# Group-norm and attention kernel on eight cores: variance in one round about a pivot, q and k weights by group, moved value, x and tail work

## The chip, the cores and the metric

One Trainium2 chip, 8 cores, in two dies of four (cores 0 to 3 and 4 to 7). Each core computes two of the sixteen images by itself; nothing passes between cores. The metric is the device time of the slowest core in microseconds (us). The kernel before takes 221.31 us, the median of 3 runs (221.26 to 221.32). A trace covers one profiled execution.

## What is computed

For each image x of 256 channels by 1024 positions:

```
xn  = group_norm(x, 8 groups of 32 channels) * gn_scale + gn_bias
q, k, v = wq xn + bq, wk xn + bk, wv xn + bv      # 8 heads of 32 channels
out = x + wo (softmax(q^T k / sqrt(32)) v) + bo
```

Everything is float32. Products that have to be accurate are made of three matmuls on rounded and remaining parts (`SPLIT_TERMS`: high x high, low x high, high x low).

## The kernel before, in words

**Steps.** A core works through two bodies (its two images, b = 0 and 1) of 32 steps. A step T takes a tile of 128 keys against 512 queries of a group of four heads: TensorE makes the scores (line 995) in two pairs of PSUM banks, ScalarE their exponentials (line 554, two instructions of 128x1024), TensorE the products with the values (line 1008, one or two tiles at a time). The sums of the exponentials over the eight tiles of a section are collected in `acc_v` by VectorE (line 767), which takes a first pair of tiles over from GpSimd (`acc_g`, line 448, at tile 1 of each section, so at step 17 of the first body), and are turned into denominators by the job "sums" on TensorE (line 901) and by VectorE (lines 685 to 703: transposes, reciprocal, product, rounding, remainder).

**Jobs.** What else TensorE does in a body stands in lists written out by hand (`FIRST_JOBS`, `SECOND_JOBS`, lines 88 to 104): step, PSUM bank, job. TensorE fills a job behind the scores and values of its step. VectorE drains it at the start of its own next step, in the order of the list (loop at line 792), and only behind the drains come that step's statistics or x chunk (lines 804 to 814) and, last, its sum of a tile (line 815). A bank is filled again only when its former job was drained (`bank_free`, line 853), and every engine works in its program order. A probs tile is one of five buffers, so an exponential waits for what read the tile five steps before.

**The prologue.** `PROLOGUE` and `PROLOGUE_DRAINS` (lines 75 to 86) order the start. x arrives in four chunks of 128 channels by 512 positions (t channel tile, h half): two transfers on SP's queue (line 380, the halves h = 0) and two on ScalarE's (line 511, the halves h = 1), followed on SP by wq, wk, wv, wo, a small table and the second image (lines 383 to 385). VectorE makes the statistics of each chunk (line 585), in the order h outer, t inner, and aggregates them (line 591). The job "mean" (line 970) multiplies the channel means by a block matrix, VectorE takes deviation and spread from it (lines 742, 746), the job "var" (line 973) does the same for the spreads, VectorE adds epsilon (line 751), GpSimd raises to the power -0.5 (line 422), VectorE forms gain and offset in three dependent instructions (lines 596, 599, 601). Then ScalarE rounds x (line 493), VectorE scales it again and takes the remainder (lines 611, 620), and TensorE makes q and k (line 935). `warm_up` products (line 1016) fill TensorE's waits at the start.

**The branch.** Before each group of heads a bound on the scores is computed (job "bound", `decide`, lines 636 to 662). It sets a flag; TensorE, VectorE and SP read it from memory and branch (`row_maxima`, `load_shift`; `DECISIONS`: steps 15 and 29 of the first body). TensorE issues nothing of the next step before its branch. With these inputs no core goes into the costly side.

**The next image.** During the first body the second image gets its statistics (steps 1 to 3), the jobs mean and var (steps 3 and 4), gain and offset (step 6), and its four chunks are rounded by ScalarE at steps 11, 13, 16, 17 (`X_STEPS`, line 115) and split by VectorE one step later, at 12, 14, 17, 18 (lines 812 to 814). The job q at step 17 needs chunks 0 and 1, the job k of the other half at step 19 needs chunks 2 and 3 (line 934). `LATE_TILES` (line 112) holds back the sum of tile 18 by one step.

**The tail** (lines 1080 to 1087) makes the last half of wo's product for the two channel tiles, in the terms that need the rounded outputs first, for both tiles, and then the terms that need the remainder.

## Time and profile before

| | us |
|---|---|
| median of 3 runs | 221.31 (221.26 to 221.32) |
| the profiled execution's own time | 221.29 |
| its span, first to last instruction, slowest core | 219.5 |
| spans of the eight cores | 216.7 to 219.5 |
| busy in the span: TensorE, VectorE, ScalarE, GpSimd | 206.3, 170.3, 165.5, 58.2 |

The rows further down are of core 7, one of the slowest, unless they name another. Times are us from the start of the span. PE is TensorE's matmuls, PEld its weight loads, DVE VectorE, ACT ScalarE, POOL GpSimd, SP SyncE. In the timeline a row is one instruction, or several of one kind that follow each other, counted by x; brackets give the idle time before it and what ended it. TensorE's granted clock is shown as full by the profile in all slices of this core; the level it really works at is read off its matmuls: one of 512 columns follows the next after 0.43 us at the lower level (1.2 GHz) and after 0.23 us at the upper (2.4 GHz).

### The profile page before, as it was taken

How to read it: one execution, taken by the hardware profiler on the slowest of the kernel's cores; microseconds unless marked ns; L12 is line 12 of the kernel's file. 1: busy time of each engine (PE TensorE's matmuls, PEld its weight loads, DVE VectorE, ACT ScalarE, POOL GpSimd, SP SyncE). 2: the span in 40 equal slices, each digit the busy share in tenths (PEclk: the TensorE clock that was granted, in tenths of full speed). 3: DMA queues.
4: the chain of work that ended last, by engine and by line, in shares of the span. 5: the costliest groups of instructions: out<-in, count | busy, mean ns of one | idle time of the engine just before them, and what ended most of it. 6: DMA issues, size and time to landing. Idle time of an engine off the chain costs nothing.

```text
span 219.5 us, 3350 instructions; the slowest of 8 cores (216.7 to 219.5 us)
## 1 busy us (share of the span) xinstructions
PE 206.3 (94%) x1234; PEld 108.7 (50%) x1234; DVE 170.3 (78%) x217; ACT 165.5 (75%) x182; POOL 58.2 (27%) x30
## 2 busy tenths in 40 slices
PE   2799999999998999989999999999999999999991
PEld 2577866555323535546655455554554334345340
DVE  2586554898799999993999399988997599298662
ACT  2256596999899779986888879995779599676700
POOL 8517744130800080005200260008000800440000
PEclk9999999999999999999999999999999999999999
DMA  7924550333400032323000043330020200000022
GB/s 140 342 97 174 213 191 3 143 145 136 153 1 0 3 143 96 145 83 113 0 4 0 0 148 143 145 143 3 0 99 35 61 3 1 0 0 3 32 63 96
DMA packets 10260, 18.12 MB, mean 83 GB/s; under 512 B 1280, under 2 KB 2304, under 8 KB 10240
## 3 DMA queue, kind: packets, MB, share of 16 engines
q1 hardware_dynamic: 9808, 17.33, 22.6%
q10 hardware_dynamic: 432, 0.53, 0.7%
q8 instruction: 12, 0.20, 0.4%
q14 instruction: 8, 0.07, 0.1%
HBM read 3.18 MB, written 2.10 MB: 24 GB/s over the span
## 4 chain that ended last, share of the span: by engine, by line
PE 48%; DVE 7%; ACT 5%; issue 5%; DVEq 0%; ACTq 0%
PE st L995 17%; PE po L1008 15%; PE pj L836 6%; ACT probs L554 5%; PE pj L901 3%; PE pj L935 3%; DVE acc_v L767 2%; DVE xl L620 1%; PE po L901 1%; PE pj L1067 1%; DVE scaled L611 1%; DVE part_l L721 1%; DVE scratch L685 1%; DVE xs L708 0%; PE pj L995 0%
## 5 line engine op out<-in xcount | busy, mean ns | idle before, releaser
L554 ACT ACTIVATE probs<-st,neg_bound 128x1024 f32<-128x1024 f32 x124 | 131.8, 1117 | 27.1 <-PE st L995 24.2
L767 DVE TENSOR_TENSOR acc_v<-acc_v,probs 128x2048 f32<-128x2048 f32 x34 | 77.8, 2288 | 2.9 <-ACT probs L554 1.1
L995 PE MATMUL st<-qs,ks 128*128 128x512 f32 x244 | 75.6, 422 | 1.6 <-ACT probs L554 1.3
L448 POOL TENSOR_TENSOR acc_g<-probs 128x1024 f32<-128x1024 f32 x16 | 38.3, 2417 | 118.3 <-ACT probs L554 118.3
L1008 PE MATMUL po<-probs,v 128*32 128x512 f32 x512 | 63.4, 600 | 0.0
L995 PEld LDWEIGHTS st<-qs,ks 128*128 128x128 f32 x244 | 40.2, 188 | 41.5 <-ACT probs L554 30.5
L1008 PEld LDWEIGHTS po<-probs,v 128*32 128x32 f32 x512 | 12.5, 108 | 29.0 <-issue 27.5
L767 DVE TENSOR_TENSOR acc_v<-acc_g,probs 128x2048 f32<-128x2048 f32 x8 | 18.3, 2284 | 2.9 <-POOL acc_g L448 2.9
L721 DVE SCALAR_TENSOR_TENSOR part_l<-pj,vec,part_h 128x512 fp32r<-128x512 f32 x12 | 9.0, 746 | 7.3 <-ACT part_h L467 7.3
L685 DVE STREAM_TRANSPOSE scratch<-pj 128x512 f32<-128x512 f32 x7 | 5.0, 713 | 11.5 <-PE pj L901 11.5
L1016 PE MATMUL st<-group_mean 128*128 128x128 f32 x26 | 7.6, 455 | 5.7 <-DMA xs<-x 5.4
L585 DVE BATCH_NORM_STATS2 bn<-xs 128x6 f32<-128x512 f32 x8 | 5.0, 682 | 6.2 <-DMA xs<-x 4.8
L1016 PEld LDWEIGHTS st<-group_mean 128*128 128x128 f32 x26 | 6.1, 326 | 6.4 <-issue 4.2
L493 ACT ACTIVATE xh<-xs,gn 128x512 fp32r<-128x512 f32 x8 | 6.2, 815 | 3.6 <-DVE gn L601 3.6
L467 ACT ACTIVATE part_h<-pj,vec 128x512 fp32r<-128x512 f32 x12 | 8.3, 689 | 0.8 <-PE pj L935 0.8
L417 POOL MEMSET ks<- 128x4096 f32 x2 | 7.0, 3514 | 5.2 <-DVE xl L620 5.2
L483 ACT ACTIVATE squares<-part_h 128x512 bf16<-128x512 f32 x13 | 8.4, 646 | 0.0
L620 DVE TENSOR_TENSOR xl<-scaled,xh 128x512 fp32r<-128x512 f32 x8 | 7.6, 961 | 0.1
L708 DVE SCALAR_TENSOR_TENSOR xs<-pj,out_bias,xs 128x512 f32<-128x512 f32 x8 | 5.8, 745 | 2.1 <-PE pj L836 1.3
L901 PE MATMUL pj<-acc_v,ones 128*32 128x512 f32 x56 | 7.4, 599 | 0.0
L417 POOL MEMSET qs<- 128x4096 f32 x2 | 7.0, 3516 | 0.1
L506 ACT ACTIVATE v<-pj 128x512 f32<-128x512 f32 x8 | 4.8, 602 | 2.5 <-PE pj L836 2.5
(147 smaller groups left out, 208.5 us busy)
## 6 DMA issues: line engine op xcount, KB each, us to landing
qs<-part_h SPq DMA_DIRECT2D x16, 256.0 KB, 2.5
ks<-part_h SPq DMA_DIRECT2D x12, 256.0 KB, 2.5
qs<-part_l SPq DMA_DIRECT2D x8, 256.0 KB, 2.5
ks<-part_l SPq DMA_DIRECT2D x6, 256.0 KB, 2.5
out<-xs SPq DMA_DIRECT2D x3, 512.0 KB, 4.3
xs<-x SPq DMA_DIRECT2D x1, 1024.0 KB, 7.5
ks<-oh SPq DMA_DIRECT2D x4, 256.0 KB, 2.5
xs<-x SPq DMA_DIRECT2D x2, 256.0 KB, 4.6
```

The costliest lines, as they stand in the source:

```text
L417: nc.gpsimd.memset(rows[:, g, :, :].bitcast(F32), value).then_inc(rows_set, 1)
L448: nc.gpsimd.tensor_tensor(acc_g[:, hs, :], probs[:, (T - 1) % RING, hs, :], probs[:, T % RING, hs, :], ALU.add).then_inc(added_g, 1)
L483: nc.scalar.activation(squares[:, n % 2, :], high[:, HALF * h:HALF * h + HALF].bitcast(F32), ACT.Square).then_inc(squared, 1)
L554: nc.scalar.activation(probs[:, T % RING, 2 * h:2 * h + 2, :], score_pairs[pair_of_scores(2 * T + h)], ACT.Exp, bias=neg_bound[:, g:g + 1] ...
L620: nc.vector.tensor_tensor(xl[:, t, hs], scaled[:, i % 2, :], xh[:, t, hs].bitcast(F32), ALU.subtract).then_inc(x_split, 1)
L721: nc.vector.scalar_tensor_tensor(out=low[:, hs], in0=bank[:, :], scalar=vec[:, BQ + int(kind == "k"), g:g + 1], in1=high[:, hs].bitcast(F3 ...
L767: nc.vector.tensor_tensor(acc_v[:, :, :], before[:, :, :], probs[:, T % RING, :, :], ALU.add).then_inc(added_v, 1)
L836: ins = nc.tensor.matmul(bank, lhs(a, t), rhs(c, t), start=i == 0, stop=i == len(terms) - 1)
L901: ins = nc.tensor.matmul(bank[D * j:D * j + D, :], ones[:, :], tile[:, j, :], start=start, stop=stop)
L995: ins = nc.tensor.matmul(score_pairs[pair_of_scores(k)][:, j, :], ks[:, g, 2 * e + j, P * m:P * m + P], qs[:, g, 2 * e + j, HALF * h:HALF ...
L1008: ins = nc.tensor.matmul(po[S % 2][D * j:D * j + D, :], v[:, T // STEPS % 2, m, P * g + D * j:P * g + D * j + D], probs[:, T % RING, j, :] ...
L1016: nc.tensor.matmul(st[0][:, 0, 0:P], group_mean[:, :], group_mean[:, :], start=True, stop=True)
```

## The change

- **Variance about a pivot.** The job mean multiplies the block matrix by the statistics' first entry of the half h = 0 (`bn[:, :, 0, 1]`), which is there after three of the four statistics; that group value is only a pivot. The job var is now four float32 matmuls instead of one: of the deviations, of the spreads, of epsilon, and of the deviations with the negated block matrix. VectorE makes the variance in two small instructions with operands in PSUM, and two further ones prepare the offset; behind the power there are the offset of tile 0, the gain, the offset of tile 1, none waiting for another. The statistics go t outer, h inner.
- **Weights.** wq and wk are loaded, rounded and split by groups of 128 columns: the first halves of q and k, wv, the second halves of q and k, wo. The second halves are rounded and split behind the prologue's other work. VectorE takes both first halves' remainders behind the job var.
- **First products.** The products of q and k of the first half are interleaved by x chunk.
- **Values.** The third value job of the first image goes from step 1 to the end of the prologue, ahead of the branch; the job "bias" goes from there to step 1.
- **Next x.** VectorE splits the four chunks at its steps 16, 16, 17, 18; ScalarE's rounding stays at 11, 13, 16, 17. The job sums of section 1 goes from step 18 to 17, and tile 18 is no longer held back.
- **Tail.** Each channel tile's three terms are finished before the next tile's.

```diff
-    (6, ("bias",)),
+    (6, ("v", 2, 1)),
...
-    ("bias",),
...
-    (1, 6, ("v", 2, 0)), (2, 7, ("v", 3, 0)), (3, 6, ("q", 0, 1, 0)),
+    (1, 7, ("bias",)), (2, 7, ("v", 3, 0)), (3, 6, ("q", 0, 1, 0)),
...
-    (17, 6, ("q", 0, 0, 1)), (18, 7, ("sums", 2)), (19, 6, ("k", 1, 0, 1)), (20, 7, ("norm", "q", 0, 0, 1)),
+    (17, 6, ("q", 0, 0, 1)), (17, 7, ("sums", 2)), (19, 6, ("k", 1, 0, 1)), (20, 7, ("norm", "q", 0, 0, 1)),
...
-LATE_TILES = (18,)
+LATE_TILES = ()
...
+X_SPLIT_STEPS = (16, 16, 17, 18)
...
+WEIGHTS = [("q", 0), ("k", 0), "v", ("q", 1), ("k", 1)]
...
+BOUND_LINKS, GN_LINKS = 5, CT + 2
...
-            for n, w in (("q", wqT), ("k", wkT), ("v", wvT), ("o", woT)):
-                sp.dma_start(raw[n], w.rearrange("(t p) o -> p t o", p=P)).then_inc(w_loaded[n], 16)
+            for n, w, g in (("q", wqT, 0), ("k", wkT, 0), ("v", wvT, None), ("q", wqT, 1), ("k", wkT, 1), ("o", woT, None)):
+                columns = slice(0, C) if g is None else slice(P * g, P * g + P)
+                sp.dma_start(raw[n][:, :, columns], w.rearrange("(t p) o -> p t o", p=P)[:, :, columns])\
+                    .then_inc(w_loaded[n if g is None else (n, g)], 16)
...
-            def rstd(number):
-                pool.wait_ge(job_drained, number)
+            def rstd(b):
+                pool.wait_ge(var_ready, CT * (b + 1))
...
+            for piece in WEIGHTS[3:]:
+                round_weight(piece)
...
+                            act.wait_ge(job_filled, bd.number(("bias",)))
...
-                    if T == 0:
-                        copy_values(Before, ("v", 1, 1), Before.number(("v", 1, 1)) - 1)
+                    if T < 2:
+                        copy_values(Before, ("v", T + 1, 1), Before.number(("v", T + 1, 1)) - 1)
...
+            nc.vector.memset(eps[:, :], EPS).then_inc(constants, 1)
+            dve.wait_ge(constants, 2 + P // D)
+            nc.vector.tensor_scalar(minus_group_mean[:, :], group_mean[:, :], -1.0, None, ALU.mult).then_inc(constants, 1)
...
-                h, t = CHUNKS[i]
+                t, h = i // NH, i % NH
...
                 dve.wait_ge(rstd_ready, b + 1)
-                nc.vector.tensor_tensor(gn[:, GAIN, :], gn[:, RSTD, :], vec[:, GN_SCALE, :], ALU.mult)\
-                    .then_inc(gn_link, 1)
-                dve.wait_ge(gn_link, 1 + (CT + 3) * b + CT + 2)
-                nc.vector.tensor_tensor(gn[:, TMP, :], gn[:, MEAN, :], gn[:, GAIN, :], ALU.mult).then_inc(gn_link, 1)
-                dve.wait_ge(gn_link, 1 + (CT + 3) * (b + 1))
-                nc.vector.tensor_tensor(gn[:, OFFSET, :], vec[:, GN_BIAS, :], gn[:, TMP, :], ALU.subtract)\
-                    .then_inc(offset_ready, 1)
+                dve.wait_ge(gn_link, 1 + GN_LINKS * (b + 1))
+                for t in range(CT):
+                    nc.vector.scalar_tensor_tensor(out=gn[:, OFFSET, t:t + 1], in0=gn[:, TMP, t:t + 1],
+                                                   scalar=gn[:, RSTD, t:t + 1], in1=vec[:, GN_BIAS, t:t + 1],
+                                                   op0=ALU.mult, op1=ALU.add).then_inc(offset_ready, 1)
+                    if t == 0:
+                        nc.vector.tensor_tensor(gn[:, GAIN, :], gn[:, RSTD, :], vec[:, GN_SCALE, :], ALU.mult)\
+                            .then_inc(gain_ready, 1)
...
+                dve.wait_ge(gain_ready, b + 1)
+                dve.wait_ge(offset_ready, CT * b + t + 1)
...
+                    dve.wait_ge(gn_link, 1 + GN_LINKS * (bd.b + 1) + CT)
                     nc.vector.tensor_tensor(gn[:, DEV, :], mv[:, :, 0], bank[:, 0:CT], ALU.subtract).then_inc(gn_link, 1)
-                    dve.wait_ge(gn_link, 1 + (CT + 3) * (bd.b + 1) + CT + 1)
+                    dve.wait_ge(gn_link, 1 + GN_LINKS * (bd.b + 1) + CT + 1)
...
-                    nc.vector.tensor_scalar(gn[:, VAR, :], bank[:, 0:CT], EPS, None, ALU.add).then_inc(job_drained, 1)
+                    for t in range(CT):
+                        nc.vector.tensor_scalar(gn[:, VAR, t:t + 1], bank[:, t:t + 1], bank[:, 2 * CT + t:2 * CT + t + 1],
+                                                bank[:, CT + t:CT + t + 1], ALU.mult, ALU.add).then_inc(var_ready, 1)
+                    dve.wait_ge(job_drained, bd.drained(("mean",)))
+                    nc.vector.tensor_tensor(gn[:, DEV, :], bank[:, 2 * CT:3 * CT], gn[:, MEAN, :], ALU.subtract)\
+                        .then_inc(job_drained, 1)
+                    dve.wait_ge(job_drained, bd.drained(job))
+                    dve.wait_ge(vec_loaded, 16)
+                    nc.vector.tensor_tensor(gn[:, TMP, :], gn[:, DEV, :], vec[:, GN_SCALE, :], ALU.mult)\
+                        .then_inc(gn_link, 1)
...
-                if job == ("mean",):
-                    split_weight("q")
-                elif job == ("var",):
-                    split_weight("k")
-                    dve.wait_ge(vec_loaded, 16)
+                if job == ("var",):
+                    for piece in WEIGHTS[:2]:
+                        split_weight(piece)
...
+            for piece in WEIGHTS[3:]:
+                split_weight(piece)
...
-                        if s - 1 in X_STEPS:
-                            scale_x(bd.b + 1, X_STEPS.index(s - 1))
-                            split_x(bd.b + 1, X_STEPS.index(s - 1))
+                        for i in range(len(CHUNKS)):
+                            if s == X_SPLIT_STEPS[i]:
+                                scale_x(bd.b + 1, i)
+                                split_x(bd.b + 1, i)
...
+            def first_products(p):
+
+                parts_of = [(kind, wh[kind], wl[kind], banks[BANK[p + i]]) for i, kind in enumerate("qk")]
+                for i in range(len(parts_of)):
+                    bank_free(p + i)
+                done = {}
+
+                def product(i, a, c, t):
+                    kind, high, low, bank = parts_of[i]
+                    if a == 0 and c == 0:
+                        pe.wait_ge(weights_rounded, WEIGHTS.index((kind, 0)) + 1)
+                        pe.wait_ge(x_rounded, t + 1)
+                    elif a == 1:
+                        pe.wait_ge(weights_split, WEIGHTS.index((kind, 0)) + 1)
+                    else:
+                        pe.wait_ge(x_split, t + 1)
+                    done[i] = done.get(i, 0) + 1
+                    return nc.tensor.matmul(bank[:, :], (high, low)[a][:, t, 0:P], (xh, xl)[c][:, t, 0:HALF],
+                                            start=done[i] == 1, stop=done[i] == len(SPLIT_TERMS) * CT)
+
+                for i in range(2):
+                    product(i, 0, 0, 0)
+                    product(i, 1, 0, 0)
+                product(0, 0, 0, 1)
+                product(0, 1, 0, 1)
+                product(0, 0, 1, 0)
+                product(1, 0, 0, 1)
+                product(0, 0, 1, 1).then_inc(job_filled, 1)
+                product(1, 1, 0, 1)
+                product(1, 0, 1, 0)
+                product(1, 0, 1, 1).then_inc(job_filled, 1)
 
             def first_scores(e):
...
-                        for e in range(2):
-                            value_tile(pj[1], 1, e)
+                        for i in range(1, 3):
+                            for e in range(2):
+                                value_tile(pj[i % 2], i, e)
...
-                    pe.wait_ge(gn_link, 1 + (CT + 3) * (bd.b + 1) + CT)
-                    ins = nc.tensor.matmul(bank[:, 0:CT], group_mean[:, :], mv[:, :, 0], start=True, stop=True)
+                    pe.wait_ge(stats_link, len(CHUNKS) * (bd.b + 2) - 1)
+                    ins = nc.tensor.matmul(bank[:, 0:CT], group_mean[:, :], bn[:, :, 0, 1], start=True, stop=True)
                 elif job[0] == "var":
                     pe.wait_ge(spread_ready, CT * (bd.b + 2))
-                    ins = nc.tensor.matmul(bank[:, 0:CT], group_mean[:, :], gn[:, SPREAD, :], start=True, stop=True)
+                    pe.wait_ge(constants, 3 + P // D)
+                    nc.tensor.matmul(bank[:, 0:CT], group_mean[:, :], gn[:, DEV, :], start=True, stop=True)
+                    nc.tensor.matmul(bank[:, CT:2 * CT], group_mean[:, :], gn[:, SPREAD, :], start=True, stop=False)
+                    nc.tensor.matmul(bank[:, CT:2 * CT], group_mean[:, :], eps[:, :], start=False, stop=True)
+                    ins = nc.tensor.matmul(bank[:, 2 * CT:3 * CT], minus_group_mean[:, :], gn[:, DEV, :],
+                                           start=True, stop=True)
                 elif job[0] == "bias":
...
-                fill(Before, job, p, int(job == ("v", 0, 1)))
+                if job == ("q", 0, 0, 1):
+                    first_products(p)
+                elif job != ("k", 0, 0, 1):
+                    fill(Before, job, p, int(job == ("v", 0, 1)))
...
             pe.wait_ge(o_rounded, ALL_SECTIONS)
             for t in range(CT):
                 out_terms(pj[t][:, :], t, 1, hs, SPLIT_TERMS[:2])
-            pe.wait_ge(o_split, ALL_SECTIONS)
-            for t in range(CT):
+                pe.wait_ge(o_split, ALL_SECTIONS)
                 out_terms(pj[t][:, :], t, 1, hs, SPLIT_TERMS[2:]).then_inc(job_filled, 1)
```

## Rows read from the trace of the kernel before

**Rows 1.** Timeline of the start, core 7.
```profile
7.17 1.88 DVE L585 BATCH_NORM_STATS2 bn<-xs 128x6 f32<-128x512 f32 x3 [2.38 <-DMA xs<-x]
...
9.41 0.59 PE L970 MATMUL pj<-mv,group_mean 128*128 128x2 f32 x2 [0.37 <-DVE mv L591]
...
10.64 0.58 PE L973 MATMUL pj<-gn,group_mean 128*128 128x2 f32 x2
...
11.26 0.16 DVE L751 TENSOR_SCALAR gn<-pj 128x2 f32<-128x2 f32 x1
...
12.70 0.16 DVE L596 TENSOR_TENSOR gn<-gn,vec 128x2 f32<-128x2 f32 x1 [0.68 <-POOL gn L422]
...
13.28 2.93 ACT L493 ACTIVATE xh<-xs,gn 128x512 fp32r<-128x512 f32 x4 [3.63 <-DVE gn L601]
...
14.24 1.41 PE L935 MATMUL st<-xh,wqh 128*128 128x512 f32 x2
...
18.83 0.62 PE L935 MATMUL st<-xl,wkh 128*128 128x512 f32 x2
```

**Rows 2.** Timeline of the first steps, core 7.
```profile
27.21 2.12 ACT L554 ACTIVATE probs<-st,neg_bound 128x1024 f32<-128x1024 f32 x2 [1.20 <-SPq L368]
...
27.52 0.95 PE L979 MATMUL pj<-vec,probs 128*128 128x1 f32 x8
...
41.32 0.38 PE L973 MATMUL pj<-gn,group_mean 128*128 128x2 f32 x2
...
42.31 2.12 ACT L554 ACTIVATE probs<-st,neg_bound 128x1024 f32<-128x1024 f32 x2 [0.49 <-PE st L995]
```

**Rows 3.** TensorE's timeline of the middle, core 7.
```profile
69.75 1.07 PE L1008 MATMUL po<-probs,v 128*32 128x512 f32 x8
71.55 1.17 PE L995 MATMUL st<-qs,ks 128*128 128x512 f32 x4 [0.73 <-ACT probs L554]
...
83.64 0.63 PE L935 MATMUL pj<-xl,wkh 128*128 128x512 f32 x2
84.11 1.25 PE L995 MATMUL st<-qs,ks 128*128 128x512 f32 x4
...
94.61 0.73 PE L935 MATMUL pj<-xh,wqh 128*128 128x512 f32 x2 [0.69 <-DVE part_l L721]
```

**Rows 4.** VectorE's timeline of the middle, core 7.
```profile
69.87 0.14 DVE L655 TENSOR_SCALAR loose<-running 1x1 int32<-1x1 f32 x1
...
71.38 4.68 DVE L767 TENSOR_TENSOR acc_v<-acc_v,probs 128x2048 f32<-128x2048 f32 x2
...
76.55 2.86 DVE L620 TENSOR_TENSOR xl<-scaled,xh 128x512 fp32r<-128x512 f32 x1
...
79.99 1.95 DVE L611 TENSOR_SCALAR scaled<-xs,gn 128x512 f32<-128x512 f32 x1
...
82.58 0.71 DVE L685 STREAM_TRANSPOSE scratch<-pj 128x512 f32<-128x512 f32 x1
...
86.15 0.74 DVE L721 SCALAR_TENSOR_TENSOR part_l<-pj,vec,part_h 128x512 fp32r<-128x512 f32 x1
```

**Rows 5.** Line 511, ScalarE's two x transfers, issue to landing.
```profile
DMA to landing us min/median/max: 3.5/4.8/6.2
```

**Rows 6.** Line 620, its eight instructions, durations in ns.
```profile
L620 DVE TENSOR_TENSOR xl<-scaled,xh x8: 686/691/2857, 14.2 to 82.0; 128x512 fp32r<-128x512 f32 x8
```

**Rows 7.** Line 611, its eight instructions, durations in ns.
```profile
L611 DVE TENSOR_SCALAR scaled<-xs,gn x8: 541/542/1946, 13.3 to 80.0; 128x512 f32<-128x512 f32 x8
```

**Rows 8.** GpSimd's timeline of the middle, core 7.
```profile
76.46 5.19 POOL L448 TENSOR_TENSOR acc_g<-probs 128x1024 f32<-128x1024 f32 x2 [17.18 <-ACT probs L554]
```

**Rows 9.** Timeline of the end, core 7.
```profile
213.15 0.69 DVE L703 TENSOR_TENSOR xl<-scratch,xh 128x512 fp32r<-128x512 f32 x1
...
214.64 1.41 DVE L708 SCALAR_TENSOR_TENSOR xs<-pj,out_bias,xs 128x512 f32<-128x512 f32 x2 [0.79 <-PE pj L1067]
```

**Rows 10.** TensorE's timeline of core 1 at the start.
```profile
10.25 0.38 PE L970 MATMUL pj<-mv,group_mean 128*128 128x2 f32 x2 [0.25 <-DVE mv L591]
```

50 lines of the change are left out of this document (28 added, 22 removed).

## The prediction

> **What bounds the kernel now.** I read the timeline of the start first, because the change is mostly there, then the timelines of TensorE and VectorE in the middle, where x and sums move, then the end. Until the first exponential one chain runs through all engines: statistics, group mean, spread, variance, power, gain and offset, rounded x at 13.28, the first product at 14.24 [rows 1]. The first exponential starts at 27.21 [rows 2], and from there to the span's end of 219.5 pass 192.3 us in which every transfer is long there. What shortens or lengthens the start therefore moves the end one to one. Behind it ScalarE and TensorE wait for each other in turn: at 42.31 an exponential had waited 0.49 for its scores [rows 2]. From 71.55 TensorE runs without a gap of its own but for one: it waits 0.69 at 94.61 for VectorE to empty a bank [rows 3]. VectorE in turn is never idle in this stretch, so its order decides when it empties something [rows 4]. Its 2.86 and 1.95 at 76.55 and 79.99 are not work: the same instructions take less elsewhere, and I come back to them.
>
> **Start: mean and statistics.** The last three statistics take 1.88 from 7.17, when the second of SP's transfers is there [rows 1]. ScalarE's earlier transfer had landed 3.5 after its issue, near 4.3 [rows 5], so in the new order its chunk is done in VectorE's idle time: the statistics end 0.63 earlier. The mean's matmul, 0.59 long, and the wait around it leave the path between aggregate and deviation, but the warm-ups issued at the last chunk stand ahead of it in TensorE's order, so I count only the 0.6, not 0.6 twice. On cores whose second chunk comes closer to the first the warm-ups end later and I count 0.3.
>
> **Start: variance.** The job var has one float32 matmul now, two passes: 0.58 cold, 0.38 at the upper clock [rows 1, 2]. It gets four, eight passes. The row like it is the job bias, eight passes in 0.95 at the upper clock [rows 2], so 0.12 a pass. At the lower clock six more passes cost between 6 x 0.12 = 0.7 and 3 x 0.58 = 1.7; I take 1.2, between them, as weight loads overlap in part. The Trainium skill, TensorE: Matmul & The Clock Gate, section LDWEIGHTS, has a weight load at columns over 1.2 GHz, which would make six passes of 128 columns 0.64 by an estimate from that page; the sum goes by the rows. The second of the two variance instructions adds 0.1. Gain and offset took 0.58 from 12.70 to 13.28 in three dependent instructions [rows 1]; two that don't wait for each other take 0.3 less. Behind the variance VectorE does two small instructions and two half remainders, about 1.15, where 1.28 passed to 12.70 before; they hide beside the power, and would cost up to 0.6 if GpSimd holds VectorE up. Sum: -0.6 + 1.2 + 0.1 - 0.3 - 0.1 = +0.3 on this core, +0.6 where the mean saves less.
>
> **Start: weights and products.** Half transfers make the first two pieces land no later. Two more issues on SP delay the table and the second image by 1 us; the latter is not read before 30. The interleaved order takes away the 0.2 in which TensorE waited for the second chunk behind the first product; q is full later, but k, which holds up the next jobs, is not. SP's copies of q move back by less than 1 us ahead of first scores that the bound holds up anyway. The second halves' rounding and remainders hide in ScalarE's and VectorE's waits for the bound and the branch; a half pair is a remainder's size, 0.69 [rows 6], on each engine, and that is the price without the cover. Prologue in all: +0.2, with bounds of -0.9 and +1.1.
>
> **Values and bias.** The third value job, twelve short products, and bias (0.95 [rows 2]) change places around the branch. The step after them waits for the first exponentials, not for TensorE: 0. The bank bias uses is empty long before; at worst a 0.5 shows, by half of bias.
>
> **Second image's variance.** The same six passes at step 4, at the upper clock: bias's eight take 0.95, var's two some 0.22 up to the next weight load, so +0.73. The next scores stand behind it, and the exponential at 42.31 waited for those [rows 2]: it is on the path. Bounds: 0.3 if half is absorbed, 0.9. The pivot's later wait is long fulfilled.
>
> **Next x and sums.** This is the large term. VectorE's x chunk is a scaling of 0.54 and a remainder of 0.69 [rows 6, 7], 1.23 together. Chunk 0 leaves the time before the branch flag. The flag, set at 70.01, comes 1.2 earlier; TensorE, held until 71.55 though its values ended at 70.82 [rows 3, 4], starts about 0.76 earlier (so -0.76, nothing if a branch takes its time behind the values). VectorE's sums of tiles 13 and 14 end at 76.06 [rows 4]; without chunks 0 and 1 at 73.6. It then does both, to 76.05, as late as ever. Now GpSimd. Its two additions from 76.46 [rows 8] are what stretches VectorE: the remainder of chunk 2 lost 2.86 - 0.69 = 2.17, the scaling of chunk 3 lost 1.95 - 0.54 = 1.41. Instructions that read PSUM went undisturbed. One that asks while the other engine has begun waits until it has ended, and they took turns: addition, remainder, addition, scaling. With exponentials 0.76 earlier, GpSimd asks at 75.7, while VectorE is in chunk 1's remainder, and VectorE asks for chunk 2's scaling only at 75.97. So I take the turns as: addition from 76.05 (one is (5.19 - 0.69) / 2 = 2.25) to 78.3, scaling to 78.85, addition to 81.1, remainder to 81.8. The Trainium skill, SBUF: State Buffer, section Who interferes with whom, says that whichever starts first holds the shared ports for a whole instruction and the other blocks; by it alone either could be next. Then, at VectorE's step 18, come the drains first: q's (0.74) to 82.5, and now sums of section 1 with its normalization, 3.57 from 82.58 to 86.15 [rows 4], to 86.1. Only then chunk 3, to 87.3. Before, chunk 3 stood ahead of them. The job k at step 19 needs chunk 3 for its last matmul; the scores behind it began at 84.11 [rows 3] and now begin near 87.55. That is +3.4 with the 0.76 and the moved sums in it, TensorE's other work up to there being the same. Against it VectorE is ahead of TensorE afterwards, and the wait of 0.69 at 94.61 goes. Net +2.7. Tile 18's sum is not late next: its reader is steps away.
>
> **Tail.** Between the remainder's end at 213.84 and the last two residuals from 214.64 [rows 9] tile 0 is finished two matmuls earlier, of 0.23: -0.3, since VectorE's two residuals follow each other and the last transfer follows the second. At worst 0, if the second is bound by its own matmuls.
>
> **Sum:** 0.2 + 0 + 0.73 + 2.7 - 0.3 = +3.3 on the profiled execution's 221.29, which lies 0.02 from the median: 224.6. This case's own range is 223.4 to 225.8.
>
> **Rivals.** *VectorE gets its scaling in first.* If chunk 2's scaling goes ahead of the waiting addition, the turns stay as they were and its remainder ends at 79.4; then 0.74, 3.57 and 1.23 give 84.9, the scores 85.15: +1.0 - 0.69 = +0.3, in all 222.2. For it: only 0.3 us lie between the two requests; against: GpSimd's is the earlier.
>
> *The clock is up when the products begin (faster).* TensorE made the products from 14.24 at 0.43 each until shortly before 18.83, where two take 0.62 [rows 1]; at the upper level those 4.2 us are 2.1. On core 1, after warm-ups without a pause, the mean took 0.38 [rows 10], the time of the upper level, and it fell back over a pause before the power. With the longer var job hardly a pause is left before the products, if eight short passes are activity enough. The Trainium skill, TensorE: Matmul & The Clock Gate, Part 1, says that sustained activity lifts the clock and a pause drops it, which this core's rows agree with; on the others warm-ups of the same kind lifted nothing. With the rival above it gives 222.2 - 2.1 = 220.1; it decides once the start gains more than 0.9. With my main case it gives 222.5.
>
> *No collision.* If VectorE's chunk 2 is done before GpSimd asks, chunk 3 ends at 83.4 and scores begin at 83.65: -0.46 - 0.69 = -1.15, in all 220.8. Against it: 1.2 us of chunk 2 lie behind 75.97, and GpSimd can hardly be later than 76.46.
>
> *Gains and losses cancel.* The second case with a prologue at its lower bound, or half the clock's gain: 221.3.
>
> **Numbers.** Main case 0.42 (224.6); VectorE first 0.23 (222.2); clock 0.15 (220.1); no collision 0.10 (220.8); cancel 0.10 (221.3). About 0.2% is what a measurement here can tell from no change. Faster 0.25, same 0.10, slower 0.65. The range of 220.6 to 225.6 leaves out most of the clock case and the main case's upper end.
>
> **What would show it.** In the profile after: var as four matmuls with eight passes; at step 17 of the first body a scaling (line of `scale_x`) and a remainder each stretched to over 2 us; chunk 3 after the transposes of sums; TensorE idle at step 19 for some 3 us, put down to the remainder of x; no wait before q at step 23. I am wrong if the step 19 wait is under 1 us (turns), if the flag does not come earlier, or if products run at 0.23 from the first.

## The result, and the profile after

The kernel after takes 227.0 us, the median of 4 runs (226.66 to 229.74), against 221.28 (220.96 to 221.32, 4 runs) for the kernel before beside it: a ratio of 1.029, with a 95% interval of 1.021 to 1.037. It is slower by 5.7 us. The forecast had the direction (slower, 0.65) and a size of 224.6, and its range ended at 225.6: too low by 2.4 at its centre. The highest of the four, 229.74, is one core's doing: its span was 227.9, those of the other seven 221.9 to 224.6. Ratios and intervals, here and below, leave out a few slower runs in which some cores showed a lower granted clock; the times are medians of all runs, except where one run alone is given.

The profiled execution took 226.66; its core 2 has the longest span, 224.9, and the eight spans go from 223.3 to 224.9. The rows are of this core unless they name another.

**A ledger of steps.** To place the loss I compared, step by step, when each step's first exponential starts, counted from the first exponential of the same core. Here and in all tables below the number is the lateness against core 7 of the kernel before; "last" is step 63. The first exponential itself hardly moved: its mean over the eight cores is 26.93 before and 26.83 after. Behind the last one the cores' spans end 12.04 later before and 11.91 after, again the mean of eight.

```
step          1      5     16     19     20     21     24   last
after      +1.30  +1.97  +1.23  +1.68  +4.99  +6.47  +5.55  +5.68
predicted    0    +0.73  -0.03    -    +4.17  +4.17  +3.48  +3.48
```

(The second line is the forecast's terms put at the steps where it had them: 0.73 for the variance, -0.76 for the flag, then 84.11 to 87.55, which is +3.44 with the flag in it, and the wait of 0.69 gone.)

So three stretches carry it: step 1 (1.3, forecast 0), the second image's variance at step 4 (0.67, forecast 0.73), and steps 16 to 24 (3.6, forecast 2.7). Now the stretches one by one.

**The start.** Timeline of the variance job and what follows; it answers to [rows 1].

```profile
10.64 0.59 PE L1043 MATMUL pj<-gn,group_mean 128*128 128x2 f32 x2
...
11.94 0.57 PE L1046 MATMUL pj<-gn,minus_group_mean 128*128 128x2 f32 x2
...
12.54 0.48 DVE L778 TENSOR_SCALAR gn<-pj 128x1 f32<-128x1 f32 x2 [1.89 <-PE pj L1046]
...
14.25 1.52 ACT L509 ACTIVATE xh<-xs,gn 128x512 fp32r<-128x512 f32 x2 [4.85 <-DVE gn L624]
```

The four matmuls are eight passes, 0.21 apart: from the start of the first to the start of the fourth matmul 1.30, which is what the six new passes cost (forecast 1.2). The variance starts at 12.54 instead of 11.26, the rounded x at 14.25 instead of 13.28, and the mean of the eight cores moves by 0.14 only (13.48 to 13.62). Between the two lies what the start saved elsewhere, and what single cores differ by in the landing of x.

**The first scores and step 1.** TensorE and ScalarE on core 7 of the kernel after, so that it stands beside [rows 2].

```profile
24.14 0.41 PE L1035 MATMUL pj<-by_head,ones 128*128 128x64 f32 x2
...
25.72 1.16 PE L909 MATMUL st<-qs,ks 128*128 128x512 f32 x4 [1.18 <-issue]
26.54 2.12 ACT L573 ACTIVATE probs<-st,neg_bound 128x1024 f32<-128x1024 f32 x2 [1.23 <-PE st L909]
26.72 0.40 PE L872 MATMUL pj<-wvh,xh 128*128 128x256 f32 x2
...
29.31 0.40 PE L872 MATMUL pj<-wvl,xh 128*128 128x256 f32 x2
29.55 1.08 PE L1069 MATMUL st<-qs,ks 128*128 128x512 f32 x4
30.21 2.12 ACT L573 ACTIVATE probs<-st,neg_bound 128x1024 f32<-128x1024 f32 x2 [1.06 <-PE st L1069]
```

The same stretch in the kernel before, on its core 7:

```profile
25.10 1.17 PE L841 MATMUL st<-qs,ks 128*128 128x512 f32 x4
26.10 0.40 PE L836 MATMUL pj<-wvh,xh 128*128 128x256 f32 x2
...
28.38 0.73 PE L995 MATMUL st<-qs,ks 128*128 128x512 f32 x2
...
29.70 2.13 ACT L554 ACTIVATE probs<-st,neg_bound 128x1024 f32<-128x1024 f32 x2
```

The first exponential waits for TensorE now (it waited for SP's branch in [rows 2]), here and on four other cores, and that of step 1 does on all eight, here for 1.06. Two things meet. The scores of tile 0 come 1.2 after the bound's matmuls, with nothing between: they wait for the copies of k. And twelve pairs of value matmuls from 26.72, each 0.236 behind the one before, stand ahead of the scores of tile 1 at 29.55.

SyncE's queue on the same core shows why k's copies are late:

```profile
18.84 1.26 SPq L348 DMA_DIRECT2D qs<-part_h  x2
20.15 0.60 SPq L356 DMA_DIRECT2D qs<-part_l  x1
20.79 1.61 SPq L348 DMA_DIRECT2D ks<-oh  x2
22.44 0.60 SPq L356 DMA_DIRECT2D ks<-ol  x1
```

The last of these in the kernel before:

```profile
21.41 0.59 SPq L343 DMA_DIRECT2D ks<-ol  x1
```

Its issue has moved from 21.41 to 22.44. In the interleaved order q is full later, and k's copies stand behind q's in the queue. The copy also takes longer to land, 3.2 after its issue where it was 2.7: it is there at 25.63 and was there at 24.10. On all eight cores of the kernel after, the scores start 0.09 after this landing, so it is what they wait for; before, they started 0.3 to 1.2 after it. The longer landing is not the interleaving's, as it stays with the start undone (below): 3.7 on the mean of the cores, against 2.6 in the kernel before. What makes it longer no run separates.

**The middle.** VectorE, GpSimd and TensorE from step 17 to step 20; it answers to [rows 3, 4, 8].

```profile
77.97 5.11 POOL L463 TENSOR_TENSOR acc_g<-probs 128x1024 f32<-128x1024 f32 x2 [16.44 <-ACT probs L573]
...
78.24 2.61 DVE L635 TENSOR_SCALAR scaled<-xs,gn 128x512 f32<-128x512 f32 x1
...
80.88 2.75 DVE L644 TENSOR_TENSOR xl<-scaled,xh 128x512 fp32r<-128x512 f32 x1
...
81.78 1.92 PE L1082 MATMUL po<-probs,v 128*32 128x512 f32 x16
...
84.22 0.70 DVE L710 STREAM_TRANSPOSE scratch<-pj 128x512 f32<-128x512 f32 x1
...
87.78 0.54 DVE L635 TENSOR_SCALAR scaled<-xs,gn 128x512 f32<-128x512 f32 x1
88.36 0.69 DVE L644 TENSOR_TENSOR xl<-scaled,xh 128x512 fp32r<-128x512 f32 x1
...
89.10 0.50 PE L1004 MATMUL pj<-xl,wkh 128*128 128x512 f32 x1 [3.10 <-DVE xl L644]
89.44 1.43 PE L1069 MATMUL st<-qs,ks 128*128 128x512 f32 x4
...
90.81 3.18 PE L1082 MATMUL po<-probs,v 128*32 128x512 f32 x16
```

Each step of this is the forecast's: GpSimd's addition holds off first chunk 2's scaling (2.61 for 0.54), then its remainder (2.75 for 0.69); the drains and the sums' normalization go first; chunk 3 is done at 89.05; TensorE waits 3.10 for it at step 19. What the forecast did not have is the last row. Sixteen value matmuls take 3.18, where the same group at 81.78 took 1.92. The granted clock says why; the columns are the stretch, TensorE's busy time with the number of its instructions, the granted clock, DMA share and GB/s:

```profile
84.00:88.00 4.00, 2.00 (x9) 1.00 0.18 66
88.00:92.00 4.00, 2.90 (x13) 0.75 0.10 37
92.00:96.00 4.00, 4.00 (x25) 0.83 0.43 161
```

Behind the idle stretch the clock is at its lower level (1.2 GHz) for part of the next 8 us. All eight cores show this wait (3.10 or 3.11) and a granted clock of 0.57 to 0.76 from 88 to 92. In the ledger it shows as the 1.48 between steps 20 and 21, where a core that keeps its clock gains 0.1 (start undone, below).

### The profile page after: what moved, and what is told of

It reads as the page before. It is cut to its first block, busy times and chain, and to the rows that moved or that the text cites. A ratio compares the mean times of both kernels' runs of the same rounds, so it can differ in the third digit from the quotient of the medians.

```text
span 224.9 us, 3402 instructions; the slowest of 8 cores (223.3 to 224.9 us)
## 1 busy us (share of the span) xinstructions
PE 209.4 (93%) x1246; PEld 110.3 (49%) x1246; DVE 174.0 (77%) x227; ACT 165.8 (74%) x184; POOL 55.7 (25%) x30
## 3 DMA queue, kind: packets, MB, share of 16 engines
HBM read 3.18 MB, written 2.10 MB: 23 GB/s over the span
## 4 chain that ended last, share of the span: by engine, by line
PE 73%; DVE 9%; ACT 7%; issue 6%; DMA 3%; POOL 0%; DVEq 0%; ACTq 0%; POOLq 0%
PE st L1069 23%; PE po L1082 20%; PE pj L872 9%; ACT probs L573 7%; PE pj L1004 6%; PE pj L970 4%; DVE acc_v L802 3%; DMA xs<-x 3%; DVE scaled L635 2%; PE st L892 2%; PE st L1090 2%; PE po L1004 1%; PE po L970 1%; PE pj L1144 1%; DVE xs L733 1%
## 5 line engine op out<-in xcount | busy, mean ns | idle before, releaser
L573 ACT ACTIVATE probs<-st,neg_bound 128x1024 f32<-128x1024 f32 x124 | 131.7, 1116 | 30.3 <-PE st L1069 28.2
L1082 PE MATMUL po<-probs,v 128*32 128x512 f32 x512 | 64.7, 611 | 0.0
L1004 PE MATMUL pj<-xl,wkh 128*128 128x512 f32 x12 | 4.0, 404 | 3.1 <-DVE xl L644 3.1
```

What stands on the lines that cost most here:

```text
L573: nc.scalar.activation(probs[:, T % RING, 2 * h:2 * h + 2, :], score_pairs[pair_of_scores(2 * T + h)], ACT.Exp, bias=neg_bound[:, g:g + 1] ...
L1004: ins = nc.tensor.matmul(bank[:, :], w[a][:, t, P * g:P * g + P], (xh, xl)[c][:, t, HALF * h:HALF * h + HALF], start=i == 0 and t == 0, st ...
L1082: ins = nc.tensor.matmul(po[S % 2][D * j:D * j + D, :], v[:, T // STEPS % 2, m, P * g + D * j:P * g + D * j + D], probs[:, T % RING, j, :] ...
```

## The experiments

**Middle undone, middle alone.** First, is the middle what it seems, and do the parts add? One kernel is the kernel after with the middle of before, the other the kernel before with the middle of after.

```diff
-X_SPLIT_STEPS = (16, 16, 17, 18)
+X_SPLIT_STEPS = (12, 14, 17, 18)
...
-LATE_TILES = ()
+LATE_TILES = (18,)
...
-    (17, 6, ("q", 0, 0, 1)), (17, 7, ("sums", 2)),
+    (17, 6, ("q", 0, 0, 1)), (18, 7, ("sums", 2)),
```

> The changed kernel with the middle as before: x chunks split at steps 12, 14, 17, 18, sums of section 1 at step 18, tile 18 late. Theory A (the loss sits where the two traces part, counted from the first exponential: +1.3 at step 1, +0.67 at step 5, -0.76 at step 16, +5.25 over steps 17 to 21, -0.92 at step 24): the middle's three terms go, 227.0 - 3.6 = 223.4 us. Theory B (the changed start, var job and transfers slow all that follows, the middle is a symptom): at most 1 us goes, 226 or more.

> The kernel before with the middle's edits alone. Theory A: 221.3 + 3.6 = 224.9 us, and TensorE waits about 3 us for the remainder of x at step 19. Theory B (the middle hurts only behind the changed start): under 222.5.

Undone: 223.37 (ratio 1.009, 1.006 to 1.012). Alone, the reverse of this diff in the kernel before: 225.22 (1.018, 1.016 to 1.021). Both within 0.4 of what was expected. They leave 2.3 and take 4.2, where the whole change takes 5.7; which core loses the clock differs from kernel to kernel, so the slowest core's parts don't add exactly. In the ledger the undone one stays flat behind step 5, here on its core 7; its slowest, core 0, is at +2.71 from step 1, for a reason that the runs on the values show:

```
step                     1      5     16     19     20     21     24   last
middle undone (core 7) +1.18  +1.85  +1.80  +1.80  +1.79  +1.79  +1.80  +1.77
middle alone (core 4)    0      0    -0.72  +0.07  +3.86  +6.19  +5.28  +5.34
```

The middle alone shows a second form of the loss. Cores 4 and 6 wait 3.10 and 3.11 at step 19; the other six have no such wait. On these six GpSimd's addition starts while chunk 1 is still being split; this is core 1, VectorE, GpSimd and TensorE:

```profile
74.66 5.12 POOL L449 TENSOR_TENSOR acc_g<-probs 128x1024 f32<-128x1024 f32 x2 [16.45 <-ACT probs L555]
...
74.66 2.88 DVE L621 TENSOR_TENSOR xl<-scaled,xh 128x512 fp32r<-128x512 f32 x1
77.47 2.58 DVE L612 TENSOR_SCALAR scaled<-xs,gn 128x512 f32<-128x512 f32 x1
...
77.60 0.52 PE L937 MATMUL pj<-xl,wqh 128*128 128x512 f32 x1 [2.55 <-DVE xl L621]
...
78.06 1.94 PE L903 MATMUL pj<-acc_v,ones 128*32 128x512 f32 x8
```

The collision takes chunk 1's remainder, the job q at step 17 waits 2.55, and the matmuls behind that wait are slow as well (eight in 1.94; eight of this kind took 1.07 at 78.81 in the kernel after). The clock fell on five of the six. Which two instructions of VectorE are stretched is a matter of some tenths of a us; two are on every core of this kernel. The last step is 3.0 to 3.1 late on three of the six and 2.58 on core 2, which kept its clock; on cores 0 and 1, 3.84 and 4.03 late, the granted clock was also 0.81 from 98 to 105.

**Sums back at step 18.** The kernel after with the job sums at step 18 alone; chunks at 16 to 18 and no late tile, as in the change.

```diff
-    (17, 6, ("q", 0, 0, 1)), (17, 7, ("sums", 2)),
+    (17, 6, ("q", 0, 0, 1)), (18, 7, ("sums", 2)),
```

> The changed kernel with the job sums of section 1 back at step 18, so that VectorE takes chunk 3 ahead of it; the collision with GpSimd stays. If the order is what costs: the 3.1 us wait at step 19 falls below 0.5, the clock stays up, total near 222.7. If the two blocked instructions cost by themselves: the wait stays above 2 us, total above 225.

224.77 in one run, where 222.7 was expected. The step 19 wait is gone, as chunk 3 ends at 85.1 instead of 89.0, but the ledger reads +1.59 at step 21 and +4.46 at step 22. TensorE at step 21, core 5:

```profile
91.60 0.74 PE L1004 MATMUL pj<-xh,wkh 128*128 128x512 f32 x2 [1.98 <-DVE part_l L746]
...
92.71 1.05 PE L1004 MATMUL pj<-xl,wkh 128*128 128x512 f32 x2
93.56 1.91 PE L1069 MATMUL st<-qs,ks 128*128 128x512 f32 x4
```

The wait came back two steps later, as one for a bank that VectorE empties too late, with slow matmuls behind it again (scores in 1.91 against 1.20), on six of the eight cores. From step 16 on the net is +2.84, where the whole middle costs +4.45. So the sums' place decides where the wait is and holds about a third of it; the rest comes from VectorE being late, and the next run asks what makes it late.

**GpSimd waits.** The kernel after, with GpSimd's addition of step 17 held until chunk 2's remainder is written, so that no scaling and remainder of chunk 2 can be stretched.

```diff
                     if m == GPS_TILES - 1:
+                        if T == 17:
+                            pool.wait_ge(x_split, len(CHUNKS) + 3)
                         for h in range(2):
```

> The changed kernel with GpSimd's two additions of step 17 behind the remainder of chunk 2; nothing else moved, sums stays ahead of chunk 3. If the collision is needed for the loss: scaling and remainder of chunk 2 take 0.54 and 0.69, the wait at step 19 falls from 3.1 to under 1 us, total near 223.5. If the order alone does it: wait 2.5 or more, total 226.

222.74 in one run, 4.3 faster than the kernel after and better than the 223.5 expected. VectorE and TensorE of core 5:

```profile
78.98 0.54 DVE L637 TENSOR_SCALAR scaled<-xs,gn 128x512 f32<-128x512 f32 x1
...
79.56 0.69 DVE L646 TENSOR_TENSOR xl<-scaled,xh 128x512 fp32r<-128x512 f32 x1
80.33 4.74 POOL L465 TENSOR_TENSOR acc_g<-probs 128x1024 f32<-128x1024 f32 x2 [18.04 <-DVE xl L646]
...
84.18 1.17 DVE L728 CAST oh<-scratch 128x512 fp32r<-128x512 f32 x1
...
87.32 0.50 PE L1006 MATMUL pj<-xl,wkh 128*128 128x512 f32 x1 [0.57 <-ACT probs L575]
```

Scaling and remainder are back at 0.54 and 0.69, the stretch that is left is 1.17 - 0.43 = 0.74 of a cast, and TensorE waits 0.57 in place of 3.10. The clock falls behind it on no core. From step 16 (+2.62) to the end (+2.93) the middle costs 0.31: with the stretch go the wait and the slow matmuls behind it. (This core was later than most at step 1, +2.72: its clock had fallen at the start.)

**The idle time filled.** The wait kept, but TensorE kept busy in it, by fourteen matmuls into a bank that the next job clears.

```diff
+                                if (bd.b, job, t) == (0, ("k", 1, 0, 1), CT - 1):
+                                    bank_free(bd.base + [j for _, _, j in bd.jobs].index(("norm", "q", 0, 0, 1)))
+                                    for _ in range(14):
+                                        nc.tensor.matmul(banks[7][:, :], wh["v"][:, 0, 0:P], xh[:, 0, HALF:N],
+                                                         start=True, stop=True)
                                 pe.wait_ge(x_split, chunks + t + 1)
```

> The kernel after, with fourteen matmuls without a use put ahead of TensorE's wait for chunk 3 of the next x at step 19 (a value weight on the part of xh that is there), so that TensorE isn't idle for 3.1 us. Theory: the late chunk costs two things, the wait (about 3.1 us) and a lower granted clock in the 4 to 6 us behind it (values at 3.18 against 1.92 for the group, steps 20 to 21 from +4.99 to +6.47). With the idle time filled the wait stays as long in all, the clock stays up, and the second part, about 1.5, doesn't come: 225.5, step 21 no later than +5.2 on the step 1 scale. Rival (the clock is no matter here, the slow values come from a late operand): nothing comes back, 227.0, or the fillers' own time is added, 227.3.

226.27 (1.022, 1.019 to 1.026). The mechanism is there: on core 4, +3.11 at step 19, +6.44 at 20 and +6.33 at 21, so nothing is added behind the wait: the rise from step 16 to 21 is 3.67, where it was 5.24. The time gave back 0.7 and not 1.5, since the slowest core was late from step 1 on (+2.72). Its clock had fallen at the start, which the next runs explain, so I made this test again below on a kernel whose start is in order.

**Values, first products, both.** Three kernels undo the start: value and bias jobs as before; first products job after job; both.

```diff
-    (6, ("v", 2, 1)),
+    (6, ("bias",)),
...
-    (1, 7, ("bias",)),
+    (1, 6, ("v", 2, 0)),
```

```diff
-                if job == ("q", 0, 0, 1):
-                    first_products(p)
-                elif job != ("k", 0, 0, 1):
-                    fill(Before, job, p, int(job == ("v", 0, 1)))
+                fill(Before, job, p, int(job == ("v", 0, 1)))
```

> The kernel after, with the value jobs and the bias job where they were before (bias ahead of step 0's end, job (v,2,0) in step 1, one value job ahead of scores 1). Theory: the first scores are late, so the second exponential waits for TensorE (1.06), and twelve value matmuls of 1.4 us stand ahead of scores 1, where six stood before; with six, step 1 starts about 0.7 earlier, at +0.6 instead of +1.3, and the end follows: 226.3. Rival (value matmuls lie beside the first exponential's 1.9 and cost nothing, step 1 is late through the late scores alone): step 1 stays at +1.3 and the time at 227.0.

> The kernel after, with the first q and k products job after job as before, not interleaved by groups. Theory: in the interleaved order q's second half is full later, SP's copies of k stand behind those of q in its queue (k high at 20.8, low at 22.4), and the first scores start at 25.7, behind the bound; in the old order the copies go about 1 us earlier, the scores lie ahead of the bound again, the first exponential is released by SP's branch as before, and values and scores 1 are done by then: step 1 at +0.2 or less in place of +1.3, first exponential within 0.3 of the kernel after, 225.8. Rival (step 1 is late through the value jobs ahead of it, whatever the copies do): step 1 at +1.0 or more, 226.9.

> The kernel after, with both the values and the first products as before. Theory: the step 1 term is gone altogether (0 to +0.2), what stays of the start is the first exponential's own time and the second image's variance (+0.7 at step 5), and the middle's +3.8: 225.7. Rival (the weights' arrival by groups of wq and wk needs the interleaved order): the first exponential is later by 0.5 to 1, 226.4.

Times 227.26 (1.026, 1.023 to 1.029), 226.77 (1.027, 1.025 to 1.029) and 226.10 (1.022, 1.019 to 1.025). The lateness at step 1 tells them apart better, mean and single cores:

```
kernel                    first exponential   step 1 late, mean (cores 0 to 7)
before                          26.93          0.00
after                           26.83          1.37 (1.58 1.63 1.30 1.17 1.36 1.26 1.48 1.18)
values undone                   26.94          1.04 (0.66 0.64 2.21 2.21 0.64 0.67 0.63 0.67)
first products undone           26.94          0.96 (0.94 1.29 0.95 0.84 0.88 0.97 0.78 1.01)
both undone                     27.07          0.07 (0.24 -0.01 0.23 -0.01 -0.01 0.00 -0.01 0.13)
```

With the value jobs back, six cores drop to 0.65, the theory's 0.6; the time missed its 226.3 by 1.0, through the other two. With the first products back, the first exponential waits for SP's branch again on all eight cores, but step 1 stays 0.96 late: my theory of 0.2 missed, and its rival, that the value jobs stand in the way whatever the copies do, came close. Both together remove it. So each alone leaves 0.65 or 0.96. The interleaved order brings the first exponential nothing: 26.83 against 26.94 is less than the cores differ among themselves.

Cores 2 and 3 of the run with values undone, at +2.21, are the fallen clock once more. TensorE of core 3:

```profile
26.18 1.46 PE L910 MATMUL st<-qs,ks 128*128 128x512 f32 x4 [1.90 <-DVE ol L747]
27.44 0.63 PE L873 MATMUL pj<-wvh,xh 128*128 128x256 f32 x2
27.87 0.63 PE L873 MATMUL pj<-wvh,xl 128*128 128x256 f32 x2
```

Its value matmuls come 0.43 a pair, where core 0 makes them 0.24 apart, and the granted clock from 28 to 32 is 0.71 against 1.00 there. TensorE had idled 1.90 and 1.81 on these two cores, 1.25 to 1.39 on the others. The length of this one stretch does not decide it: at the same place 1.35 to 1.38 idle dropped the clock on core 6 of the kernel with the middle undone and on cores 0 and 2 of the filled one, and 1.65 left it on core 0 of the kernel in which GpSimd waits. So the slowest core of this kernel, core 3, gained nothing, and the filled run's late core 4 shows the same at the start: 2.11 idle, then 0.43 a pair. The profile of the kernel after has no core of this kind.

**The tail, the middle mended, the start and middle undone.** Four kernels for parts by themselves: the tail's order in the kernel before; the same with chunks at 14, 14, 17 and 18; the tail with the middle of after and GpSimd waiting; and the kernel after with start and middle undone, which leaves the variance, the weights by groups and the tail.

```diff
-            pe.wait_ge(o_split, ALL_SECTIONS)
-            for t in range(CT):
+                pe.wait_ge(o_split, ALL_SECTIONS)
```

The chunks' steps, in the second of them (the last is the two undoings above together):

```diff
+X_SPLIT_STEPS = (14, 14, 17, 18)
```

> The kernel before with the tail's order of products alone (the wait for the last section's split inside the loop, so each half of the output is finished by itself). Theory: TensorE's last products of the first half end earlier and the first half's output addition and its DMA with them; the ledger of the kernel after shows the stretch behind the last exponential about 0.5 shorter than before, so 220.5 (-0.5). Rival (the shorter end there has another cause, such as the later value sums; by itself the order gives the 0.79 us wait back only in part): 220.9 to 221.1, no change that can be told.

> The kernel before with the tail's order, and the next x split at steps 14, 14, 17 and 18 (sums and scores as before). Theory: what gains at step 16 in the kernel after (-0.76) is that chunks 0 and 1 are not split at step 12, ahead of the flag's way; with them at 14 the gain is there, and the wait of 3.1 us is not, as chunks 2 and 3 lie as before: 221.0 - 0.76 - 0.5 = 219.8. Rival (chunks at 14 stand beside GpSimd's addition and hold the exponential's bound up there, or the gain belongs to step 16 alone): 220.5 or more.

> The kernel before with the middle of the kernel after (next x at 16, 16, 17 and 18, sums at 17, no late tile), GpSimd's addition of step 17 waiting for chunk 2's remainder, and the tail's order. Theory: with the turns between VectorE and GpSimd gone the middle is worth -0.76 at step 16 and about +1.0 behind it, as on the kernel after with the same wait (+0.3 in all from step 16 on), and the tail -0.5: 220.8. Rival (the middle is a loss by its later chunks even without the turns): 222 or more.

> The kernel after with value and bias jobs, first products and the whole middle as before: what is left of the change is the variance in one round, wq and wk loaded by groups, and the tail. Theory: the new variance job of the second image costs 0.7 at step 5, the prologue's first exponential is where it was (mean of the cores 26.8 and 26.9), the tail gives 0.5: 221.2, within 0.3 of before. Rival (the prologue gains over 0.5 once the first products stand in their old order): 220.6 or less; rival (the prologue loses): 222 or more.

```
kernel                                       time    ratio    95% interval
tail alone                                  220.89   0.9989   0.998 to 0.9998
tail, chunks at 14, 14, 17, 18              221.16   1.000    0.999 to 1.001
tail, middle of after, GpSimd waits         220.93   0.999    0.998 to 1.0001
after, start and middle undone              221.91   1.0032   1.0021 to 1.0044
```

The tail is worth 0.1, not 0.5: the first residual starts 7.56 after the last step's first exponential instead of 7.77, the second 8.26 instead of 8.44. The last kernel's ledger shows the variance's 0.67 at step 5 again and 0.64 at the end; its time is 0.9 over before, 0.7 more than expected, so the prologue gains nothing that would pay for the longer variance.

The chunks at 14 gave -0.74 at step 16, as expected, but lost it by step 24 (+0.28), so the rival held; the wait that is 0.69 in [rows 3] is 1.48 there. VectorE has 1.23 more to do behind the flag, and passes it on to TensorE one round later. The middle of after with GpSimd waiting ends at -0.11, and its time is within 0.2 of the 220.8 expected: the chunks at 16 to 18 and the sums at 17 cost nothing once the stretches are gone, and gain nothing either.

**Three last runs.** GpSimd's wait with chunks at 14, the filled wait with start undone, and GpSimd's wait alone (chunks as before); the first and the last with the tail. The edits are those shown above.

> The kernel before with the tail's order, the next x at steps 14, 14, 17 and 18, and GpSimd's addition of step 17 waiting until chunk 2's remainder is written. Theory: at 14 the flag gains 0.74 at step 16, but VectorE's queue behind it ends no earlier (run with chunks at 14: second value wait grew from 0.69 to 1.48 at step 23, part_l), since the remainder is stretched from 0.69 to 2.77; with GpSimd waiting VectorE gets some 2 us back and that wait goes: -0.74 - 0.69 - 0.25 (tail) = 219.4. Rival (the stretch only moves on to chunk 3 and the next part_l, as it does for the cast in the earlier run with the wait): 220.7 or more.

> The kernel after with value jobs and first products as before, and fourteen matmuls without a use in the wait of step 19. In the run without them (226.1, ratio 1.0221) two cores waited 3.11 at a kept clock and reached step 21 at +3.8, the others fell to 0.5 and reached it at +6.4. Theory of the clock: all cores are at +3.9 at step 21, the slowest core is 2 to 2.5 faster, ratio 1.011 to 1.013. Rival (the fall is chance of the core, or the fillers only change places with it): 1.020 or more.

> The kernel before with the tail's order and GpSimd's addition of step 17 waiting for chunk 2's remainder, the chunks where they were. Theory: VectorE's remainder and scaling are no longer stretched (2.86 and 1.95 against 0.69 and 0.54, some 3.5 us), later ones are in part, and TensorE's waits at steps 18 and 23 (0.69) shrink: 220.2. Rival (the turns cost nothing in the order of before, as other work covers them): 220.7 to 221, as with the tail alone.

The clock first. The filled kernel takes 224.31, ratio 1.013 (1.011 to 1.016), against 1.022 without the fillers: the fallen clock alone is worth 0.9%, some 2 us of the time. The run without fillers holds the comparison within one kernel, since two of its eight cores kept the clock. Core 0 and core 4, both with the same wait:

```profile
87.41 0.50 PE L1004 MATMUL pj<-xl,wkh 128*128 128x512 f32 x1 [3.11 <-DVE xl L645]
87.74 1.09 PE L1069 MATMUL st<-qs,ks 128*128 128x512 f32 x4
88.76 1.92 PE L1082 MATMUL po<-probs,v 128*32 128x512 f32 x16
```

```profile
88.04 0.79 PE L1004 MATMUL pj<-xl,wkh 128*128 128x512 f32 x1 [3.11 <-DVE xl L645]
88.63 1.91 PE L1069 MATMUL st<-qs,ks 128*128 128x512 f32 x4
90.47 3.64 PE L1082 MATMUL po<-probs,v 128*32 128x512 f32 x16
```

```
step                              16     19     20     21     24   last
start undone, core 0 (kept)     +0.14  +0.61  +3.92  +3.81  +2.89  +2.93
start undone, core 4 (fallen)   -0.07  +0.38  +4.18  +6.40  +5.49  +5.62
start undone, filled, core 1    +0.56  +1.04  +4.35  +4.24  +3.33  +3.40
```

Their spans are 221.0 and 224.7. With the fillers the rise from step 16 to 21 is 3.68, core 0's 3.67, and no longer 6.47; all eight cores of that run had their sixteen value matmuls in 1.92 or 1.93. The profiles of four kernels have this wait unfilled on every core (after, values undone, first products undone, start undone), 32 waits of 3.10 to 3.13. Five cores kept the clock and rose by 3.66 to 3.69; it fell on 27, of which 24 rose by 5.05 to 5.38 and three by 6.30 to 6.47. So a fall costs 1.4 to 1.7, and on three cores 2.6 to 2.8.

GpSimd's wait, on the other hand, gives nothing in the order of before: 221.42 (1.0001, 0.999 to 1.001) alone and 221.82 (1.001, 1.0001 to 1.003) with the chunks at 14. Both rivals held in that nothing was gained; the second one's range, 220.7 to 221, was itself 0.4 too low, with the kernel before at 221.37 beside it. One stretch moved to chunk 3; this is VectorE and GpSimd of the kernel with the wait alone, core 2:

```profile
78.27 4.90 POOL L450 TENSOR_TENSOR acc_g<-probs 128x1024 f32<-128x1024 f32 x2 [18.04 <-DVE xl L622]
...
79.68 0.75 DVE L723 SCALAR_TENSOR_TENSOR part_l<-pj,vec,part_h 128x512 fp32r<-128x512 f32 x1 [1.49 <-ACT part_h L469]
...
80.97 2.75 DVE L622 TENSOR_TENSOR xl<-scaled,xh 128x512 fp32r<-128x512 f32 x1
```

In the change's order VectorE spends the time of GpSimd's addition on drains and sums, most of which go undisturbed, and chunk 3 comes after it. There the wait pays. In the order of before chunk 3 lies beside the addition, so one of the chunks is stretched in any case; and for most of the time won VectorE stands idle, 1.49, until ScalarE has drained q, so that chunk 3 is done no earlier after the first exponential than before (55.6 against 55.5). No version tried beats the kernel before by more than a measurement can tell; the tail alone, 0.1%, is the best.

## Why the prediction was right in direction and wrong in size

Two steps failed: the step behind the moved value jobs and k's late copies, put at 0, cost 1.3 to 1.4, and TensorE's clock behind the wait of step 19, left out of the sum, cost 1.6.

**Statistics, variance, gain.** Predicted +0.2 for the prologue, with 1.2 for the variance's passes. The six passes measured 1.3, and the first exponential's mean over the cores moved by -0.10. The passes were right; the prologue's sum, 0.3 too high, can't be told apart from the spread of the cores (25.5 to 28.2 in the kernel before).

**Values and bias: the step that failed in kind.** "The step after them waits for the first exponentials, not for TensorE: 0". It waits for TensorE: 1.37 on the mean of eight cores. The forecast priced the place of the jobs and not their lengths: between the scores of tile 0 and tile 1 there were six pairs of value matmuls and bias, 1.42 + 0.86 = 2.28 on core 7, and now there are twelve pairs, 2.83. That is 0.55 more. The scores of tile 0 are late by 0.62 (25.10 to 25.72), the first exponential is 0.67 earlier on this core (27.21 to 26.54), and the scores of tile 1 had 0.66 to spare (28.38, for an exponential at 29.70 that follows its scores by 0.66). 0.55 + 0.62 + 0.67 - 0.66 = 1.18, as measured there. The bound of "at worst a 0.5" had only half of bias in it.

**First products and SP's queue.** "SP's copies of q move back by less than 1 us ahead of first scores that the bound holds up anyway". The shift of q's copies was right (0.67, 18.17 to 18.84), and its cover was not: it was the last of k's copies, issued 1.03 later and landed 1.5 later, that the scores waited for, and on five of eight cores the first exponential no longer waited for SP's branch but for these scores. The cover was named but never compared with the landing, and that the landing itself would take longer was not in the forecast. Undone alone, this term is worth 0.4 of the 1.37, the values alone 0.7 on the six cores that kept the clock, the two together 1.3.

**Second image's variance.** +0.67 measured, +0.73 predicted. Right.

**Next x and sums.** Flag and start: -0.74 measured in the middle alone's and chunks-at-14's ledgers, -0.76 predicted. Turns: both stretches where the forecast had them (scaling 2.61, remainder 2.75). Chunk 3 behind the sums, a wait of 3.10 at step 19 where "some 3 us" was forecast; the scores behind the job k come 3.07 later than before, beyond what steps 1 and 5 had added (89.44 - 27.50 - 1.97 against 84.11 - 27.21), 3.44 forecast. The wait at step 23 is gone: -0.92 in the ledger, forecast -0.69. **Mis-sized by one omission:** TensorE's clock. The forecast's term ended with TensorE going on as before; it went on at the lower level (1.2 GHz) for a while, which cost 1.6 on core 2 (a rise of 5.24 from step 16 to 21, against 3.67 at a kept clock) and 2.8 on core 4 of the kernel with the start undone. The forecast had used the clock only as a rival in which it comes up, never as what a long idle stretch takes away. The Trainium skill, TensorE: Matmul & The Clock Gate, Part 1, says that an idle TensorE goes back to half rate; the traces agree on 27 of the 32 cores with this wait; five kept it.

**Tail.** -0.3 predicted; the second residual moved by -0.18, the mean spans by -0.1, and the time of the tail alone by -0.13 beside its own kernel before (220.89 and 221.02). Right sign, too large.

**The sum.** +3.3 predicted, +5.4 in the profiled spans (219.5 to 224.9). Step 1 accounts for 1.3 of the difference and the middle for 0.8 (1.6 for the clock less 0.8 for terms that came out smaller). The four rivals all lay lower: VectorE did not get its scaling in first, the clock did not come up (the products on core 7 still follow each other after 0.43 until 17.27), there was a collision (on all eight cores the scaling took 2.60 or 2.61 and the remainder 2.75 to 2.77), and nothing cancelled. The range had only the doubts about turns in it, and these pulled down; nothing pulled up by more than one term's bound.

## What to carry to other kernels

A wait has two prices: its length, and the slower matmuls behind it. Where a change makes TensorE idle for two or three us, add the second one from rows of the same matmul at both levels, here 1.4 to 2.8 us for a wait of 3.1 on the cores where the clock fell; filler matmuls show it by an experiment, and removing the wait is better than filling it.

When a matmul job moves ahead of the next scores, compare lengths of everything between two scores before and after, and not only who is waited for today; and when a cost is said to be hidden by something, subtract the two arrival times, in the queue order in which they will be issued.

An engine without idle time can pass a gain on as a later wait. Chunks out of the flag's way gave 0.74 at step 16 and it was gone at step 24; taking one stretch away as well did not keep it. Less work for VectorE there was not tried.

## What the hardware showed that was not expected

The same wait of 3.11 us dropped TensorE's clock on six of eight cores of one execution and left it on two, with identical programs; idle stretches of 1.35 to 2.56 dropped it on some cores and left it on others (the value matmuls of the start, the sums of step 17, the products of step 21). So the time of such a kernel is set by the least lucky of eight cores: the two cores' spans are 221.0 and 220.4, the slowest's 224.7.

VectorE's new instruction that negates the block matrix took 3.37, where a memset of a matrix of that size (line 591) takes 0.17. These are its row and GpSimd's memset in the kernel after:

```profile
1.57 3.51 POOL L432 MEMSET ks<- 128x4096 f32 x1
...
1.79 3.37 DVE L598 TENSOR_SCALAR minus_group_mean<-group_mean 128x128 f32<-128x128 f32 x1
```

It ends at 5.16 with the memset's end at 5.08. It costs nothing here, since the second chunk's statistics wait for their transfer until 7.82. The Trainium skill, SBUF: State Buffer, section Who interferes with whom, lets a scaling in its two-port form block beside a GpSimd instruction for the latter's whole length; the row agrees.

Where both engines kept asking, they took turns, one instruction each: addition, scaling, addition, remainder. Each of VectorE's two then lasted about as long as one addition (2.61 and 2.75, with 5.11 for two additions), which is what makes one collision cost 4 us and not 2.
